# Expert results stored to one row per chosen pair and added at the end, in place of indirect adds into zeroed sums

### Which function is being tuned?

```python
rw = softmax(x @ Wr); topw, topi = top_k(rw, 2); topw = topw / sum(topw)
# layer 0: one shared expert for every row, and 2 of 8 experts of width 512, gelu
x = x + gelu(xn @ W1s + b1s) @ W2s + b2s + sum_over_chosen(topw * (gelu(xn @ W1[e] + b1[e]) @ W2[e] + b2[e]))
# layer 1: 2 of 8 experts of width 341, silu(h1) * h3
x = x + sum_over_chosen(topw * ((silu(xn @ w1[e]) * (xn @ w3[e])) @ w2[e]))
```

### What was edited?

- The indirect DMAs of the experts no longer add: each pair has its own row (row i for the first choice, 4096 + i for the second), each spare slot a row of its own, and the stores of different blocks don't wait for each other. The result has four buffers.
- At the end both rows of every pair are read back in four quarters (two DMAs each, 4 MB in all for a mixture) and added by VectorE. The second mixture then stores its output in four quarters, and routing no longer stores x beforehand.
- No sums are zeroed. The slots of a mixture are cleared by one DMA of 128 long runs from a cleared copy in the inputs: those of the first mixture in the first layer norm, those of the second in the attention stage, behind its first loads.
- In routing, all splits of weights into high and low parts come ahead of the softmax, with six buffers in place of four.

```diff
-STAGED = 4
+STAGED = 6
...
-                if x_rows is not None:
-                    sp.wait_ge(rows_ready, 3 * CHUNKS)
-                    sp.dma_start(x_rows[2].rearrange("(t p) d -> p t d", p=P), x_rows[1][:, :, :]).then_inc(x_out, 16)
-                    sp.wait_ge(x_out, 16)
...
-                for e in range(4):
+                for e in range(ex.count):
                     split(e)
...
-                for e in range(4, ex.count):
-                    split(e)
...
-                    nc.gpsimd.iota(rows[k][:, :, P], [[P, TILES]], base=0, channel_multiplier=1).then_inc(numbered, 1)
+                    nc.gpsimd.iota(rows[k][:, :, P], [[P, TILES]], base=k * N, channel_multiplier=1).then_inc(numbered, 1)
...
-    ADDED = TILES4 * 16
+    SENT = TILES4 * 16
+    Y_RING = 4
+    QUARTERS = 4
+    QT = TILES // QUARTERS
...
-        y_rows = s.sbuf("y_rows", [P, 2, TILES4, P])
+        y_rows = s.sbuf("y_rows", [P, Y_RING, TILES4, P])
...
+        def wait_sent(eng, r):
+
+            eng.wait_ge(sent[r % Y_RING], (r // Y_RING + 1) * SENT)
...
+        def pair_rows(k, h):
+
+            return rows[k][:, h * QT:(h + 1) * QT, 0:P].bitcast(F32)
...
-                        sp.wait_ge(added, (r - ROWS_RING + 1) * ADDED)
+                        wait_sent(sp, r - ROWS_RING)
...
-                sp.wait_ge(added, BLOCKS * ADDED)
-                if shared:
-                    for h in range(2):
-                        tiles = slice(h * TILES // 2, (h + 1) * TILES // 2)
-                        sp.dma_start(rows[0][:, tiles, 0:P].bitcast(F32), sums[h * N // 2:(h + 1) * N // 2, :].rearrange(
+                for r in range(BLOCKS - Y_RING, BLOCKS):
+                    wait_sent(sp, r)
+                for h in range(QUARTERS):
+                    for k in range(2):
+                        at = k * N + h * QT * P
+                        sp.dma_start(pair_rows(k, h), sums[at:at + QT * P, :].rearrange(
                             "(t p) d -> p t d", p=P)).then_inc(sums_in[h], 16)
+                if out is not None:
+                    for h in range(QUARTERS):
+                        sp.wait_ge(summed, h + 1)
+                        sp.dma_start(out[h * QT * P:(h + 1) * QT * P, :].rearrange("(t p) d -> p t d", p=P),
+                                     x[:, h * QT:(h + 1) * QT, :]).then_inc(stored, 16)
+                    sp.wait_ge(stored, QUARTERS * 16)
...
-                if shared:
+                if out is None:
                     for c in range(CHUNKS):
-                        pe.wait_ge(sums_in[c // (CHUNKS // 2)], 16)
+                        pe.wait_ge(paired, c // 2 + 1)
                         if c >= 2:
...
-                    if r:
-                        pool.wait_ge(added, r * ADDED)
                     for k in range(TILES4):
                         nc.gpsimd.indirect_dma_start(
                             sums, bass.IndirectOffsetOnAxis(taken[:, r % ROWS_RING, k, P:P + 1], 0),
-                            y_rows[:, r % 2, k, :], None, compute_op=ALU.add).then_inc(added, 16)
-                pool.wait_ge(added, BLOCKS * ADDED)
+                            y_rows[:, r % Y_RING, k, :], None).then_inc(sent[r % Y_RING], 16)
...
-                    if r >= 2:
-                        dve.wait_ge(added, (r - 1) * ADDED)
+                    if r >= Y_RING:
+                        wait_sent(dve, r - Y_RING)
                     gate = taken[:, r % ROWS_RING, :, P + 1:P + 2].bitcast(F32).broadcast_to([P, TILES4, P])
-                    nc.vector.tensor_tensor(y_rows[:, r % 2, :, :], yt_ps[:, :].rearrange("p (k d) -> p k d", k=TILES4),
+                    nc.vector.tensor_tensor(y_rows[:, r % Y_RING, :, :], yt_ps[:, :].rearrange("p (k d) -> p k d", k=TILES4),
                                             gate, ALU.mult).then_inc(rows_ready, 1)
...
-                if shared:
-                    for c in range(CHUNKS):
-                        xs = x[:, c * W:(c + 1) * W]
-                        dve.wait_ge(turned, c + 1)
-                        nc.vector.tensor_tensor(xs, xs, y_ps[:, c % 2, :], ALU.add).then_inc(summed, 1)
+                for h in range(QUARTERS):
+                    dve.wait_ge(sums_in[h], 32)
+                    if out is None:
+                        nc.vector.tensor_tensor(pair_rows(0, h), pair_rows(0, h), pair_rows(1, h),
+                                                ALU.add).then_inc(paired, 1)
+                        for c in (2 * h, 2 * h + 1):
+                            xs = x[:, c * W:(c + 1) * W]
+                            dve.wait_ge(turned, c + 1)
+                            nc.vector.tensor_tensor(xs, xs, y_ps[:, c % 2, :], ALU.add).then_inc(summed, 1)
+                    else:
+                        xs = x[:, h * QT:(h + 1) * QT, :]
+                        nc.vector.tensor_tensor(xs, xs, pair_rows(0, h), ALU.add).then_inc(paired, 1)
+                        dve.wait_ge(paired, h + 1)
+                        nc.vector.tensor_tensor(xs, xs, pair_rows(1, h), ALU.add).then_inc(summed, 1)
...
                             load_u(1, 1)
                             for b in range(1, BLOCKS):
                                 load_edges(0, b)
+                            sp.dma_start(clearing[0], clearing[1]).then_inc(cleared, 16)
                         next_u(c, 1, c * PAIRS + 2)
...
+                        sp.wait_ge(cleared, 16)
...
-    sums0 = scratch("sums0", [N + W, P])
+    sums = scratch("sums", [2 * N + SLOTS, P])
     ex0 = Experts(nc, "ffn0", True, [P] * 4, a["weights0"], a["bias0"])
     ex1 = Experts(nc, "ffn1", False, [P, P, 85], a["weights1"], None)
 
+    def clearing(ex):
+        return [t.rearrange("(p r) c -> p (r c)", p=P) for t in (ex.slots, a["spare_rows"])]
+
     with Scope(nc, "front") as s:
+        cleared = s.sem("cleared")
         x, xn = s.sbuf("x", [P, N]), s.sbuf("xn", [P, N])
-        cleared = s.sem("cleared")
-        clears = [(ex.slots.rearrange("(b q) c -> q b c", q=W), a["spare_rows"].rearrange(
-            "q (o c) -> q o c", o=1).broadcast_to([W, BLOCKS, ROW]), cleared) for ex in (ex0, ex1)]
-        clears += [(rows.rearrange("(b p) d -> p b d", p=P), a["zeros"].rearrange(
-            "p (o d) -> p o d", o=1).broadcast_to([P, rows.shape[0] // P, P]), cleared) for rows in (sums0, out[N:N + W, :])]
-        layer_norm(nc, "norm0", x, xn, a["row_of"], x_from=a["x_t"], ahead=clears)
+        layer_norm(nc, "norm0", x, xn, a["row_of"], x_from=a["x_t"], ahead=[(*clearing(ex0), cleared)])
...
-        experts(nc, "ffn1", x, xn, ex1, rows, slot, expert_of, out, a["identity"], None)
+                     (x, x_tile))
+        experts(nc, "ffn1", x_tile, xn, ex1, rows, slot, expert_of, sums, a["identity"], None, out)
...
-    spare_rows = np.zeros((W, ROW), np.int32)
-    spare_rows[:, P] = N + np.arange(W)
+    spare_rows = np.zeros((SLOTS, ROW), np.int32)
+    spare_rows[:, P] = 2 * N + np.arange(SLOTS)
```

More of the change, by code:

```diff
@@ L552, in dispatch @@
             s.sem, ("high_ready", "low_ready", "counted", "ones_ready", "gated"))
-        x_out = s.sem("x_out")
         packed = [s.sem(f"packed{i}") for i in range(STAGED)]
@@ L711, in dispatch, with experts @@
         s.clear_sems()
-def experts(nc, stage, x, xn, ex, rows, slot, expert_of, sums, identity_dram, started):
+def experts(nc, stage, x, xn, ex, rows, slot, expert_of, sums, identity_dram, started, out=None):
     shared, widths = ex.shared, ex.widths
@@ L749, in experts @@
             bias = s.sbuf("bias", [P, W_RING + 1, 8])
-        const_in, scattered, added, stored = map(s.sem, ("const_in", "scattered", "added", "stored"))
+        const_in, scattered, stored = map(s.sem, ("const_in", "scattered", "stored"))
+        sent = [s.sem(f"sent{i}") for i in range(Y_RING)]
         w_in = [s.sem(f"w_in{i}") for i in range(W_RING)]
@@ L755, in experts @@
         y_mm, y_taken, yt_mm, rows_ready = map(s.sem, ("y_mm", "y_taken", "yt_mm", "rows_ready"))
-        sums_in = [s.sem(f"sums_in{h}") for h in range(2)]
-        turned, summed = s.sem("turned"), s.sem("summed")
+        sums_in = [s.sem(f"sums_in{h}") for h in range(QUARTERS)]
+        paired, turned, summed = s.sem("paired"), s.sem("turned"), s.sem("summed")
         W_DMAS = 2 if shared else 1
@@ L1007, in attention @@
 def attention(nc, x_dram, xn_dram, edges_dram, absent_dram, w_t, bias, a_parent, a_child,
-              head_cols, head_blocks, gather_w, scales, identity_dram, x_out, u_dram, s_dram):
+              head_cols, head_blocks, gather_w, scales, identity_dram, x_out, u_dram, s_dram, clearing):
     PAIR = 4 * PART
@@ L1287, in attention @@
             mix_mm, num_taken, den_taken = map(t.sem, ("mix_mm", "num_taken", "den_taken"))
-            final, x_ready = t.sem("final"), t.sem("x_ready")
+            final, x_ready, cleared = t.sem("final"), t.sem("x_ready"), t.sem("cleared")
             def mixed(c, side, half):
@@ L1660, in network @@
                 st.clear_sems()
```

(12 more changed lines are left out.)

### Where does the old version spend its time?

One profiled execution on the slowest core, in us unless ns is written; L12 is line 12 of the kernel. 1 busy time (PEld: TensorE's weight loads), 2 busy tenths in 40 slices (PEclk: granted clock), 3 DMA queues, 4 the chain that ended last, 5 costly groups with the idle time before them and its releaser, 6 DMA issues. The chain is left out here.

```text
span 2464.9 us, 22149 instructions
## 1 busy us (share of the span) xinstructions
PE 1830.5 (74%) x7213; PEld 1025.3 (42%) x7213; DVE 1412.6 (57%) x2049; ACT 1267.3 (51%) x1527; POOL 462.1 (19%) x340
## 2 busy tenths in 40 slices
PE   5299996564777264499999999999999937028873
PEld 1133332453665122255554555455545514016652
DVE  2178885542544126776759576967696744116652
ACT  1144442263555026786868686868686813014431
POOL 0000000373666400000000000000000001655665
PEclk7699998587988666699999999999999976559996
DMA  9899993332776321300111021102110032526763
GB/s 169 178 296 312 314 314 137 158 116 73 171 165 137 58 101 70 116 18 18 59 61 43 18 60 60 43 18 69 55 40 35 1 122 85 190 64 158 172 154 44
DMA packets 169872, 275.58 MB, mean 112 GB/s; under 512 B 16873, under 2 KB 131177, under 8 KB 150441
## 3 DMA queue, kind: packets, MB, share of 16 engines
q1 hardware_dynamic: 139178, 253.69, 33.4%
q0 software_dynamic: 30592, 20.60, 5.9%
HBM read 205.99 MB, written 83.12 MB: 117 GB/s over the span
## 5 line engine op out<-in xcount | busy, mean ns | idle before, releaser
L1487 ACT ACTIVATE rows_picked<-rows_u,rows_big_gap 128x1024 fp8e4<-128x1024 f32 x640 | 682.4, 1137 | 44.3 <-PE rows_sel_ps L1433 28.5
L1433 PE MATMUL rows_sel_ps<-rows_picked,attn_vz 128*102 128x512 fp8e4 x2048 | 534.9, 382 | 31.0 <-DVE rows_sums L1540 20.3
L1596 DVE TENSOR_TENSOR rows_picked<-rows_picked,rows_edges 128x512 int32<-128x512 int32 x512 | 347.0, 685 | 115.2 <-ACT rows_picked L1487 99.4
L1433 PEld LDWEIGHTS rows_sel_ps<-rows_picked,attn_vz 128*102 128x102 bf16 x2048 | 255.9, 126 | 245.6 <-DVE rows_picked L1596 41.3
L1409 PE MATMUL rows_pair_ps<-rows_edges,attn_vz 128*102 128x512 fp8e4 x1024 | 302.7, 382 | 54.0 <-DMA rows_edges<-edge_bytes 53.9
L1528 DVE TENSOR_SCALAR rows_picked<-rows_u,attn_gap 128x1024 fp8e4<-128x1024 f32 x384 | 285.3, 743 | 43.8 <-PE rows_sel_ps L1433 41.4
L623 POOL IOTA route_rank_i<- 128x256 int32 x2 | 0.9, 444 | 1576.0 <-issue 1129.5
L302 PE MATMUL graph_feat_ps<-graph_sim,graph_g 128*128 128x512 f32 x512 | 238.5, 609 | 11.1 <-ACT graph_sim L334 11.1
L1422 PE MATMUL rows_hole_ps<-rows_holes,attn_feats 128*128 128x512 fp8e4 x768 | 206.2, 381 | 0.0
L1409 PEld LDWEIGHTS rows_pair_ps<-rows_edges,attn_vz 128*102 128x102 bf16 x1024 | 131.0, 128 | 177.5 <-issue 103.3
L334 ACT ACTIVATE graph_sim<-graph_sim 128x2048 f32<-128x2048 f32 x64 | 122.3, 1911 | 151.6 <-DVE graph_sim L376 151.6
(11 more groups left out here) (199 smaller groups left out, 2297.0 us busy)
## 6 DMA issues: line engine op xcount, KB each, us to landing
graph_adj<-adj SPq DMA_DIRECT2D x64, 1024.0 KB, 8.1
ffn_wts<-ffn_pack SPq DMA_DIRECT2D x23, 1066.0 KB, 5.4
ffn_wts<-ffn_pack SPq DMA_DIRECT2D x23, 1024.0 KB, 5.0
edge_bytes<-graph_edges SPq DMA_DIRECT2D x64, 256.0 KB, 8.1
rows_edges<-edge_bytes SPq DMA_DIRECT2D x64, 256.0 KB, 3.3
rows_u<-u_rows SPq DMA_DIRECT2D x16, 1024.0 KB, 4.7
ffn_slots<-spare_rows SPq DMA_DIRECT2D x2, 5980.0 KB, 70.0
ffn_taken<-ffn_slots SPq DMA_DIRECT2D x46, 260.0 KB, 2.9
```

What stands on the lines that cost most here:

```text
L1433: last = nc.tensor.matmul(sel_ps[0:2 * PART, i, hf, :], vz[:, j, g, i * 2 * PART:(i + 1) * 2 * PART], mask(picked[:, (n * TILES + j) % RIN ...
L1487: last = nc.scalar.activation(mask(picked[:, (n * TILES + j) % RING, i, :]), u[:, g % 2, i, :], ACT.Relu, bias=big_gap[:, j, h:h + 1], sca ...
L1596: nc.vector.tensor_tensor(picked[:, (n * TILES + j) % RING, :, :], picked[:, (n * TILES + j) % RING, :, :], edges[:, j:j + 1, :].broadcast ...
```

### What were the times without the change?

| what | us |
| --- | --- |
| median of 3 runs | 2466.76 |
| profiled execution: its own time / its span | 2466.66 / 2464.9 |
| last VectorE operation of the first layer norm, start | 42.19 |
| first matmul of the graph stage, start | 100.19 |
| first mixture: first and last indirect add, start | 614.5, 840.2 |
| first mixture: read of the sums issued, last turn by TensorE | 843.44, 856.73 |
| second mixture: routing's store of x to the output issued, first scatter to slots | 2103.83, 2118.60 |
| second mixture: first and last indirect add, start | 2231.6, 2456.1 |

### Did it help?

Faster: a run takes 5.0% less time than it did.

The kernel takes 2340.73 us (median of 4 runs, 2339.51 to 2349.11) against 2466.48 beside it: a ratio of 0.9499, 95% interval 0.9483 to 0.9515. The forecast was 2355, range 2335 to 2388.

A forecast was written before the change was run, and what follows sets the result against it. It took SyncE's short-row clears to hold the start, GpSimd's adds the first mixture, and TensorE's waits for VectorE the second's free pace. Gains 52 + 42 + 6 + 12 = 112 us from 2466.8 gave 2355 us, range 2335 to 2388.

The forecast's parts named there:

- The start: Start of the graph stage: one long-run clear lets constants issue near 44 us, first matmul near 48 not 100.19; 52 us gained.
- the prediction's slower case: Whole kernel: stores no cheaper than adds, clears no quicker than 70 us to landing; 2526 us, chance of slower 0.02.
- The first mixture: First mixture's blocks: GpSimd's adds set 9.9 us a block, plain stores allow 8.16; about 42 us gained after the read-back.
- The larger read-back of the end: End of the first mixture: reading twice the bytes and adding takes some 6 us longer.
- The second mixture: Second mixture: free pace 9.25 us, plain stores gain about 25 us, final read, add and store return some 19; 6 gained.
- The routing stages: Routing: no longer waiting for its store of x brings the scatters forward by about 12 us.
- The clear in the attention stage: Attention stage: the clear lies behind the loads needed first and is counted as nothing.

### Why was the prediction right in its large terms and left one out?

The measured 2340.73 us (126 us gained) lies within the range of 2335 to 2388; the forecast of 2355 was 14 us too high, of which 11.1 are the two routing stages and 2.7 the second mixture's end.

**Main cause.** The kernel became faster in three places: 52.6 us at the start, 42.3 in the first mixture's blocks, and 23.1 in the two routing stages; the second mixture's end added 8.7. Each of the first two gains removes two costs that do their harm together: many bytes to clear and short rows at the start, adding DMAs and the wait for their landing in the mixture. With one of the two put back alone, at most 6.9 us of the 52.6 and some 9 of the 42.3 came back. In routing, the weights' splits now come early enough that their stores no longer end the stage, and a store of x is gone.

**The start: size right, mechanism half right.** The step was that the graph stage waits until SyncE has issued the clears in short rows, and that one clear of long runs brings the first matmul to about 48; it came at 47.64. But the time that SyncE spends on issuing there is not work on short rows. In the trace of before, the summary of the line that issues the clears (ns min/median/max) shows two equal DMAs:

```profile
L118 SPq DMA_DIRECT2D ffn_slots<-spare_rows x2: 713/20383/40053, 2.0 to 2.8; - x2
```

The first takes 0.71 us to issue and its twin behind it 40.05, and with one short-row clear alone SyncE again needs 0.73. (The 70 us that the prediction's slower case gave a clear are the median of these two, which landed after 50.6 and 89.3 us.) The 40 us are therefore read as a wait for room behind DMAs in flight, though no run here shows the queue's depth. What set the time is bytes over rate, with what the layer norm hides taken off. The last of the four clears of before was issued as follows, and its landing (KB, us from issue to landing) stands in the fence below it:

```profile
83.19 11.51 SPq L118 DMA_DIRECT2D out_rows<-zeros  x1
```

```profile
out_rows<-zeros SPq DMA_DIRECT2D x1, 256.0 KB, 15.4
```

So the 14520 KB in rows of 520 and 512 bytes, issued from 2.05 us on, landed by 83.19 + 15.4 = 98.6, 154 GB/s; the same 14520 KB in long runs landed within 52 us, 288 GB/s. Start of the graph stage: one clear in long runs 47.64, one in short rows 53.80, all in long runs 54.54, all in short rows 100.19. Either half of the change alone brought over 45 of the 52 us, because the layer norm covers the first 42 us in any case.

The Trainium skill, page "DMA: Bandwidth & Descriptors", section "Specifications", puts the smallest transfer for line rate at 512 B; for these copies from DRAM to DRAM the measurement differs, as rows of 520 bytes moved at 120 GB/s and runs of 47,840 bytes at 253. The page "Perfetto Trace Analysis" of the Trainium skill, section "DMA Optimizations", has it that DMAs under 2 KB carry much overhead each; if each row of a clear counts as one such transfer, the runs agree.

**The first mixture: right, and the cause is the pair of add and wait.** The step was that GpSimd, at 9.9 us for a block, sets the pace, and that plain stores let blocks follow at 8.16 us. They followed at 8.17, and the stage shrank by 42.3 us (42 forecast). From the first gated result to the last add into x it took: plain without wait 201.6 us; plain, but each block waiting for the landing of the one before, 206.8; adds without the wait 210.6; adds with the wait 253.5, above the 243.9 of before, in part as the end now reads twice the bytes. (In the runs that changed only other stages it took 201.8 to 204.9, so the two middle figures are good to some 3 us.) GpSimd needs 7.1 to 7.7 us for four adds, under the pipeline's 8.17, and only with some 2.4 us of waiting for the landing on top does it become the limit. The larger read-back of the end (4 MB for 2) cost 5.8 us from the last store's issue on (23.7 for 17.9), as forecast (6).

**The second mixture: right.** The step was that its free pace is 9.25 us, close to the 9.9 of the adds, and that reading, adding and storing at the end gives most of the gain back. Blocks follow at 9.24 us; counted from the first scatter the last store comes 24.5 us earlier, and the end gives 16.3 back (25.1 us from last store to end, 8.8 before), where 19 were forecast.

**The routing stages: one term left out, one too large.** I counted 12 us for the second routing, from its store of x, and nothing for the new order of the splits. The first routing shrank by 8.7 us and the second by 14.4. With only the old order put back they took 49.0 and 49.7 us in place of 40.4 and 42.8, so the order is worth 15.5 us, and the store of x, with the two more buffers, 7.5. (The share of the second routing is good to some 2.5 us only: with the new order it took 42.7 to 45.2 us from run to run.) That the second routing came near its 12 us is luck: the two errors nearly cancel. The store of x was sized by its own time to landing, as these rows of before give it (the second fence: KB, us from issue to landing):

```profile
2071.61 32.17 SPq L567 DMA_DIRECT2D ffn_pack<-route_parts  x8
2103.83 0.95 SPq L570 DMA_DIRECT2D out_rows<-back_x_tile  x1
```

```profile
out_rows<-back_x_tile SPq DMA_DIRECT2D x1, 2048.0 KB, 12.0
```

The store of x landed at 2115.8. But the last store of split weights, issued at 2103.45, landed only at 2108.9, and the stage waits for that too: without the store of x it could end about 7 us earlier, not 12.

The order moves that last store. With the old order put back alone it landed at 440.0 us in the first routing and at 2015.4 in the second, with VectorE's chain done at 440.18 and 2011.46; in the kernel after the stores land at 420.5 and 1991.0, and VectorE's chain, done at 429.29 and 1998.13, ends both stages. A second cost lies beside it. While GpSimd subtracts, VectorE's operations of two inputs take up to 2.6 us in place of 0.42 or less (in the first routing of before 2.61 and 2.44 for two that take 0.42 after), and the old order put five of the subtractions in the first routing and four in the second beside VectorE's chain. The page "SBUF — State Buffer" of the Trainium skill, section "SBUF: two separate sides", says that GpSimd and VectorE lock a shared pair of ports in turns, and that a VectorE operation with two inputs in SBUF needs it; the trace agrees, as the reciprocal between them, with one input, stayed at 0.35 us. No run takes the stretching away alone. By the ends above, doing so would bring at most 0.2 us in the first routing and nothing in the second, as long as the last splits are stored so late.

**The clear in the attention stage: right.** It was counted as nothing, and the stage took 1160.3 us with it taken out (1159.9 before the change) and 1159.2 to 1164.0 in the kernels that have it.

### What carries over to other kernels?

Before a queue that an early stage depends on, add up bytes over the measured rate of that row length and take off what the stage ahead hides; then either half of a repair (fewer bytes, longer runs) may do nearly all. Where an engine's turn is work plus a wait, compare each of them with the pace of the rest of the pipeline: here at most 7.7 us of adds fitted under 8.17, and 2.4 us more did not. And before a store or a stretched operation at the end of a stage is priced, look for the chain that ends just behind it: a store of x that took 12.0 us to land was worth only 7.5, as other stores landed 7 us before it, and VectorE's stretched chain ended at most 0.2 us behind the stores of the split weights; it was moving the splits forward that gained 15.5 us.

### What did the runs show of the hardware that was not expected?

- Copies from DRAM to DRAM of 5980 KB took 51.0 us from issue to landing in rows of 520 bytes and 24.2 us in runs of 47,840, with 2 MB of loads ahead of them; several long ones together moved at 288 GB/s.
- The time that SyncE spends on issuing a DMA isn't that of the DMA: of two equal clears the first took 0.71 us to issue and landed after 50.6, its twin right behind it took 40.05 us to issue.
- An indirect DMA that adds takes GpSimd 1.55 us for 128 rows of 512 bytes, one that stores 0.96; from issue to landing the two differ little (3.7 and 3.8 us, median).
